# Iota, exponents and keys read from PSUM, and a u-weighted one-hot made by ScalarE, in a five-layer graph kernel

## The chip, the cores and the metric

The kernel runs on one core of a Trainium2 chip. The metric is the device time of one execution in microseconds (us), the median of three runs.

## The reference

A graph has 6,250 nodes with 64 features and 200,000 edges sorted by destination. All is float32. Five message-passing layers follow each other, with residual layer norms between groups of them:

- an attention layer with edge features: a score per edge from source, destination and edge features, a softmax over the edges of each destination, and a weighted sum of messages;
- two dot-product attention layers with 4 heads of 16 features, again with a softmax per destination;
- two spline layers with two knots: `msg = (1 - u) * Z0[src] + u * Z1[src]`, summed over the edges of a destination, divided by their count, plus `x @ lw + b`, then relu. `u` is one number per edge;
- a last layer that sums values taken at the destination into the source nodes.

## The kernel before, in words

**Tiling.** Edges are cut into 1616 tiles of 128 (edges on partitions), padded so that a tile's destinations lie in one block of 128 nodes (49 blocks). Eight tiles make a chunk (`CH`), 202 chunks a pass. Sixteen chunks make a super-step (`SUPER` = 128 tiles); a pass has 13, the last with 10 chunks.

**A pass.** A projection (TensorE, evacuated by DVE: `evac_*`, L1059 to L1089) makes a node table in DRAM. GpSimd then gathers source rows: `gather` (L518) issues one indirect DMA per tile (L524), each for 128 rows of 65, 64, 64, 128 or 128 floats by pass, into 16 slots (attention) or 4 (spline). SyncE loads the indices of a chunk (`load_idx`, L408) once the slot's last reader has freed it: DVE by `r_dve`, ScalarE by `r_act`. In GpSimd's queue nothing but these gathers stands.

**Attention passes** (one edge-feature, "ef"; two dot). A super-step has three parts. *Score part*: DVE makes a one-hot of node against edge (L1094, bf16 rows against `iotaP`), TensorE multiplies (L778/L779 for ef, L783 for dot), DVE adds or multiplies the gathered rows in (L1113, L1122) and reduces; ScalarE (dot) copies the rows into `big`. *Middle*: the segment maximum by scans, the exponent on ScalarE (L626), its transposes (L809), a copy into `S` (L630), and a correction factor (L814, L1215). *Aggregation*: for each chunk DVE makes the one-hot of edge against node `hot` (L1100: `iotaF` against `relC`, both in SBUF), copies the exponents into `msg` (L1223), and multiplies rows with them (L1225, one instruction per head); TensorE adds eight products (`add_chunk`, L742) into the PSUM accumulator, opened and closed by seven zero matmuls (L728, L732). `hot` and `msg` have two buffers each; `b_free` gives them back. L1237 adds the accumulator to SBUF.

**Spline passes.** There is no super-step. `linear` (L1246) makes, for each chunk, the one-hot, then three products and sums of the gathered 128-float rows with `invC` (1 - u) and `uC` (L1254, L1257, L1261); TensorE adds eight products of 65 columns.

**Final stage.** For each chunk DVE makes a node one-hot (L1094), compares keys with keys (`same`, L1335), finds the first of equal keys in a tile (L1341, L1344 to L1350), and GpSimd adds rows to DRAM tables by 8 indirect DMAs (L542) of 128 rows. Chunks alternate between two buffers.

The order is that of loops on each engine with semaphores between them; no planner is involved. A few lines of it:

```
for r in range(CH):
    pool.indirect_dma_start(slot(kind, j)[:, r, :], None, table, ...).then_inc(g_row[j], 16)   # L524
V.tensor_tensor(hot..., iotaF[:, :]..., relC[:, ds(k0, CH)]..., ALU.is_equal)                     # L1100
link(V.tensor_tensor(accS4, accS4, accP, ALU.add))   # L1237, accP is PSUM
```

## Time and profile before

| what | value |
|---|---|
| runs | 15031.65, 15015.09, 15019.85 us; median 15019.85 |
| profiled execution: span | 15013.8 us |
| busy: PE, PEld, DVE, ACT, POOL | 8143.6, 7485.6, 5527.0, 988.4, 11103.7 us |
| share of the span | 54%, 50%, 37%, 7%, 74% |
| granted TensorE clock, in each of 40 slices | 5 tenths of full speed (1.2 GHz) |
| DMA, mean | 58 GB/s |

The profiled execution has no separate device time in the listing; its span, from first to last instruction, is 15013.8 us, 6.05 us under the median of the runs. POOL is GpSimd, ACT is ScalarE, DVE is VectorE, PE is TensorE's matmul and PEld its weight load. A busy share is an average over stages; the idle time of an engine that isn't the bottleneck costs nothing. In the trace one float32 matmul appears as two records.

### The profile page before, as it was taken

The page shows a single profiled execution, that of the slowest core. Times are in us where ns is not written, and L with a number is a line of the kernel's source. Part 1 is how long each engine was busy: PE and PEld are TensorE (multiplying, and loading weights), DVE is VectorE, ACT ScalarE, POOL GpSimd, SP SyncE. Part 2 cuts the span into 40 slices and gives each one's busy share as a digit, 9 for nine tenths or more (in the row PEclk, how much of TensorE's full clock was granted, in tenths as well). Part 3 has the DMA queues.
Part 4 walks back from the last instruction along what each step waited for, and adds up shares of the span by engine and source line. Part 5 has one row for each costly group of instructions (what it writes and reads, how often), then busy time and mean ns, then how long its engine had stood idle before and what let it go on. Part 6 is the DMA issues. An engine that isn't in the chain of part 4 may idle for free.

```text
span 15013.8 us, 155978 instructions
## 1 busy us (share of the span) xinstructions
PE 8143.6 (54%) x36062; PEld 7485.6 (50%) x36063; DVE 5527.0 (37%) x10201; ACT 988.4 (7%) x2824; POOL 11103.7 (74%) x9743
## 2 busy tenths in 40 slices
PE   3988886666666566666433333433333444444442
PEld 3777776566656556666433333333333444444442
DVE  2333333444445344444422222322222333333333
ACT  1111111000000000000000000000000000000000
POOL 4777773777776677777477777577777588888885
PEclk5555555555555555555555555555555555555555
DMA  4333331122221222222111111111111344444444
GB/s 135 70 70 74 77 77 37 43 50 50 49 48 35 50 47 46 46 46 48 41 50 50 50 50 50 47 50 50 50 50 50 57 68 70 68 69 69 68 70 109
DMA packets 950561, 874.97 MB, mean 58 GB/s; under 512 B 565876, under 2 KB 686786, under 8 KB 946364
## 3 DMA queue, kind: packets, MB, share of 16 engines
q0 software_dynamic: 492512, 427.63, 17.8%
q1 hardware_dynamic: 457947, 446.42, 10.3%
q14 instruction: 92, 0.75, 0.0%
q8 instruction: 10, 0.16, 0.0%
HBM read 778.23 MB, written 95.05 MB: 58 GB/s over the span
## 4 chain that ended last, share of the span: by engine, by line
POOL 68%; issue 21%; PE 4%; DMA 3%; DVE 2%; SPq 0%; POOLq 0%; ACT 0%; DVEq 0%; ACTq 0%
POOL ring L524 39%; POOL sums L542 14%; POOL linN L524 11%; POOL hN L524 3%; DMA sums<-ring,idxb 2%; PE acc L742 2%; PE acc L716 1%; PE acc L709 0%; DMA big<-sums 0%; PE acc L778 0%; PE acc L783 0%; DMA relrow<-rel_d 0%; POOL big L511 0%; DVE hN L1362 0%; PE acc L732 0%
## 5 line engine op out<-in xcount | busy, mean ns | idle before, releaser
L524 POOL DMA_INDIRECT ring<-tab,idxb x5728 | 6195.4, 1082 | 2434.0 <-issue 1744.1
L742 PE MATMUL acc<-msg,hot 128*128 128x65 f32 (+1 forms) x16160 | 3429.9, 408 | 2879.6 <-DVE msg L1261 2840.1
L742 PEld LDWEIGHTS acc<-msg,hot 128*128 128x128 f32 x16160 | 3337.5, 319 | 2995.6 <-issue 2995.4
L542 POOL DMA_INDIRECT sums<-ring,idxb x1616 | 2588.9, 1602 | 603.8 <-issue 439.6
L524 POOL DMA_INDIRECT linN<-tab,idxb x1776 | 1728.0, 973 | 541.3 <-issue 541.3
L783 PE MATMUL acc<-dstN,hot 128*128 x6464 | 1452.0, 423 | 857.0 <-DVE hot L1094 856.1
L783 PEld LDWEIGHTS acc<-dstN,hot 128*128 128x128 f32 x6464 | 1400.8, 331 | 924.3 <-issue 923.6
L849 PE MATMUL acc<-dstN,hot 128*128 x3232 | 741.5, 424 | 1639.9 <-DVE hot L1094 1639.9
L849 PEld LDWEIGHTS acc<-dstN,hot 128*128 128x128 f32 x3232 | 704.7, 331 | 1676.7 <-issue 1676.7
L1100 DVE TENSOR_TENSOR hot<-iotaF,relC 128x1024 f32<-128x1024 f32 x1010 | 1234.1, 1222 | 675.9 <-PE acc L742 651.6
L1254 DVE TENSOR_TENSOR msg<-ring,invC 128x512 f32<-128x512 f32 x404 | 279.7, 692 | 3039.3 <-DMA ring<-tab,idxb 3039.3
L778 PE MATMUL acc<-rhsE,efs 64*128 64x65 f32 x3232 | 1104.5, 442 | 185.8 <-DVE S L1115 70.1
L1094 DVE TENSOR_SCALAR hot<-relrow,iotaP 128x1024 f32<-128x1024 bf16 (+1 forms) x808 | 564.1, 702 | 1208.3 <-DMA relrow<-rel_d 1154.4
L778 PEld LDWEIGHTS acc<-rhsE,efs 64*128 64x128 f32 x3232 | 800.5, 306 | 221.0 <-issue 124.5
L1350 DVE CAST idxb<-Fm 128x8 int32<-128x8 f32 x202 | 38.2, 189 | 1950.8 <-DMA sums<-ring,idxb 1950.8
L860 PE MATMUL acc<-ring,big 128*128 128x64 f32 x3232 | 731.3, 421 | 0.0
L860 PEld LDWEIGHTS acc<-ring,big 128*128 128x128 f32 x3232 | 713.6, 333 | 0.0
L524 POOL DMA_INDIRECT hN<-tab,idxb x576 | 546.5, 949 | 175.5 <-issue 175.5
L1225 DVE TENSOR_TENSOR msg<-big,S 128x128 f32 (+1 forms) x1818 | 497.3, 328 | 0.0
L604 ACT COPY efs<-efs 64x128 f32 (+1 forms) x1616 | 341.3, 292 | 1601.1 <-DVEq L1117 1446.2
L1122 DVE SCALAR_TENSOR_TENSOR Fm<-acc,linN 128x512 f32<-128x512 f32 x148 | 102.1, 690 | 619.0 <-DMA linN<-tab,idxb 588.4
L779 PE MATMUL acc<-dstN,hot 128*128 x1616 | 303.4, 188 | 0.0
(234 smaller groups left out, 5046.4 us busy)
## 6 DMA issues: line engine op xcount, KB each, us to landing
relrow<-rel_d SPq DMA_DIRECT2D x808, 256.0 KB
ring<-keyR_d SPq DMA_DIRECT2D x202, 512.0 KB, 4.7
ring<-tab,idxb POOLq DMA_INDIRECT x5728, 2.5
efs<-eft_dram SPq DMA_DIRECT2D x202, 256.0 KB
linN<-tab,idxb POOLq DMA_INDIRECT x1776
sums<-ring,idxb POOLq DMA_INDIRECT x1616, 3.2
sums<-linN SPq DMA_DIRECT2D x16, 1568.0 KB, 17.5
big<-sums SPq DMA_DIRECT2D x16, 1568.0 KB, 7.0
```

Source lines behind the costliest of these rows:

```text
L524: pool.indirect_dma_start(slot(kind, j)[:, r, :], None, table, bass.IndirectOffsetOnAxis(ap=idxb[:, j, r:r + 1], axis=0)).then_inc(g_row[j ...
L542: pool.indirect_dma_start(sums_d[j * CH + r], bass.IndirectOffsetOnAxis(ap=idxb[:, j, r:r + 1], axis=0), sums_out[:, j, r * D:(r + 1) * D] ...
L604: ins = A.copy(ef[:, j % 2, r, :], efRF[:, j % 2, ds(at[r], P)])
L742: ins = T.matmul(accF[:, ds(at[r], cols)], hot[:, j % 2, r * P:(r + 1) * P], rhs(r), start=False, stop=False)
L778: T.matmul(d[:, 0:65], ef[:, j, st, :], rhsE[:, :], start=True, stop=True)
L779: ins = T.matmul(d[:, 65:68], hotB[:, j, st * P:(st + 1) * P], dstB[:, ds(o * 2, 3)], start=True, stop=True)
L783: ins = T.matmul(d, hot[:, j % 2, st * P:(st + 1) * P], dstN[:, ds(o, D)], start=True, stop=True)
L849: ins = T.matmul(acc[:, j, r * D:(r + 1) * D], hot[:, j, r * P:(r + 1) * P], dstN[:, ds(o, D)], start=True, stop=True)
L860: ins = T.matmul(acc[:, 2 + j, r * D:(r + 1) * D], same[:, j, r * P:(r + 1) * P], h_edge[:, j, r * D:(r + 1) * D], start=True, stop=True)
L1094: V.tensor_scalar(to[:, j % 2, :], relrow[:, j % 2, :], iotaP[:, 0:1], None, ALU.is_equal).then_inc(hot_rdy, 1)
L1100: V.tensor_tensor(hot[:, j % 2, :].rearrange("p (s n) -> p s n", n=P), iotaF[:, :].unsqueeze(1).to_broadcast([P, CH, P]), relC[:, ds(k0, C ...
L1225: ins = V.tensor_tensor(msg[:, j, :, q * w:(q + 1) * w], b[:, :, q * w:(q + 1) * w], ex[:, :, q:q + 1].to_broadcast([P, CH, w]), ALU.mult)
```

## The change

- A copy of `iotaF` lies in PSUM (`iotaS`), and L1100's one-hot reads it there.
- The exponents are transposed into PSUM (`exP`) and read there by DVE; ScalarE's copy into `S` is gone. `exP` holds half a super-step, so the aggregation runs in two halves: before chunk 8 TensorE transposes the second half, for which DVE waits (`x_rdy`). The products of all heads are one instruction.
- Spline passes: the table's rows are Z0, a one, and Z1 - Z0 (129 floats, `ZW`). TensorE multiplies gathered rows directly, first with the one-hot (65 columns), then with `uhot`, the one-hot scaled by u (64 columns). ScalarE makes `uhot` by eight scaled copies a chunk. DVE makes the one-hot only. A slot's index load waits for TensorE (`b_free`).
- Final stage: the keys of a chunk and the triangle mask `tri` are read from PSUM.
- The zero matmuls cover 476 columns instead of 512; W1 - W0 is formed once; the evacuation of the spline projection has two more copies per group.

```diff
@@ -127,10 +130,9 @@
-S = sb("S", [P, 4, P])
-R = sb("R", [P, 4, P])
-Fm = sb("Fm", [P, 4, P])
-Mx = sb("Mx", [P, 4, P])
+quads = sb("quads", [P, 4, 4, P])
+S, R, Fm, Mx = (quads[:, i, :, :] for i in range(4))
+uhot = quads[:, :, :, :].rearrange("p (j a) b c -> p j (a b c)", j=2)
...
...
@@ -206,6 +206,13 @@
+HALF = SUPER // 2
+exP = sm[:, 0:4 * HALF]
+iotaS = sm[:, 2 * P:3 * P]
+facP = sm[:, 3 * P:3 * P + 4]
+tri = sm[:, 0:P]
+keyP = sm[:, P:P + 2 * CH].rearrange("p (j s) -> p j s", j=2)
...
...
@@ -284,8 +292,8 @@
-TABS = [tab0, tab64[0], tab64[1], tab128[0], tab128[1]]
-WIDTH = {"ef": 65, "dot": D, "spline": 2 * D}
+TABS = [tab0, tab64[0], tab64[1], tabS[0], tabS[1]]
+WIDTH = {"ef": 65, "dot": D, "spline": ZW}
...
...
@@ -399,7 +407,7 @@
     relse = {"ef": [("r_dve", r_dve)], "dot": [("r_dve", r_dve), ("r_act", r_act)],
-             "spline": [("r_dve", r_dve)]}[kind]
+             "spline": [("b_free", b_free)]}[kind]
...
...
@@ -625,16 +635,25 @@
-            for q in range(pairs):
-                a.wait_ge(tr_rdy, t_tr.next())
-                A.copy(S[:, q * 2:q * 2 + nb, :].rearrange("p h e -> p (h e)"),
-                       acc[:, q, 0:nb * P]).then_inc(tr_cp, 1)
...
+    else:
+        def weigh(k, j):
+            a.wait_ge(hot_rdy, t_hr.next())
+            for r in range(CH):
+                ins = A.activation(uhot[:, j, r * P:(r + 1) * P], hot[:, j, r * P:(r + 1) * P], ACT.Copy,
+                                   scale=uC[:, ds(k + r, 1)])
+            ins.then_inc(msg_rdy, 1)
+        with loop(a, CHUNKS // 2, [(t_hr, 2)]) as i:
+            for j in range(2):
+                weigh(i * (2 * CH) + j * CH, j)
...
...
@@ -725,24 +744,40 @@
     for b in range(GROUPS):
-        T.matmul(acc[:, b, :], zeroW[:, :], zeroM[:, :], start=True, stop=False)
+        T.matmul(acc[:, b, 0:USED], zeroW[:, :], zeroM[:, 0:USED], start=True, stop=False)
...
     for b in range(GROUPS):
-        ins = T.matmul(acc[:, b, :], zeroW[:, :], zeroM[:, :], start=False, stop=True)
+        ins = T.matmul(acc[:, b, 0:USED], zeroW[:, :], zeroM[:, 0:USED], start=False, stop=True)
...
+def add_rows(k0, j):
+    at = offsets(k0)
+    z = slot("spline", j)
+    pe.wait_ge(hot_rdy, t_hot.next())
+    pe.wait_ge(g_row[j], rows[j].next(CH * 16))
+    for r in range(CH):
+        T.matmul(accF[:, ds(at[r], D + 1)], hot[:, j % 2, r * P:(r + 1) * P], z[:, r, 0:D + 1],
+                 start=False, stop=False)
+    pe.wait_ge(msg_rdy, t_msg.next())
+    for r in range(CH):
+        ins = T.matmul(accF[:, ds(at[r], D)], uhot[:, j % 2, r * P:(r + 1) * P], z[:, r, D + 1:ZW],
+                       start=False, stop=False)
+    ins.then_inc(b_free, 1)
...
...
@@ -756,6 +791,14 @@
         grp = 4 if kind == "ef" else 8
         ng = CH // grp
         cols = D + heads
+        def exponents(half):
+            hold(pe)
+            at = slice(half * HALF, (half + 1) * HALF)
+            for q in range(heads):
+                ins = T.transpose(exP[:, q * HALF:(q + 1) * HALF], R[at, q, :], ident[at, at])
+            ins.then_inc(x_rdy, 1)
         def super_step(s, chunks):
...
@@ -804,36 +847,38 @@
             pe.wait_ge(e_rdy, t_e.next())
-            for q in range(pairs):
-                for k in range(nb):
-                    ins = T.transpose(acc[:, q, k * P:(k + 1) * P],
-                                      R[:, q * 2 + k, :], ident[:, :])
-                ins.then_inc(tr_rdy, 1)
+            exponents(0)
...
-            T.matmul(sm[:, 0:heads], hprev[0:heads, :], small4[0:heads, 4:4 + heads],
+            T.matmul(facP[:, 0:heads], hprev[0:heads, :], small4[0:heads, 4:4 + heads],
                      start=True, stop=True).then_inc(f_all, 1)
-            pe.wait_ge(tr_cp, t_tc.next(2 * pairs))
+            pe.wait_ge(tr_cp, t_tc.next(pairs))
             open_acc()
-            with loop(pe, chunks // 2, [(t_hot, 2), (t_msg, 2)]) as h:
-                for j in range(2):
-                    add_chunk(s * SUPER + (h * 2 + j) * CH, j,
-                              lambda r: msg[:, j, r, 0:cols], cols, True).then_inc(b_free, 1)
+            for half, n in ((0, HCH), (1, chunks - HCH)):
+                if half:
+                    exponents(1)
+                with loop(pe, n // 2, [(t_hot, 2), (t_msg, 2)]) as h:
+                    for j in range(2):
+                        add_chunk(s * SUPER + half * HALF + (h * 2 + j) * CH, j,
+                                  lambda r: msg[:, j, r, 0:cols], cols).then_inc(b_free, 1)
             close_acc()
...
+        use = USE[kind]
         open_acc()
-        with loop(pe, CHUNKS // 2, [(t_hot, 2), (t_msg, 2)]) as i:
-            for j in range(2):
-                add_chunk((i * 2 + j) * CH, j, lambda r: msg[:, j, r, 0:65], 65,
-                          True).then_inc(b_free, 1)
+        with loop(pe, CHUNKS // use, [(t_hot, use), (t_msg, use)] +
+                  [(rows[j], CH * 16) for j in range(use)]) as i:
+            for j in range(use):
+                add_rows((i * use + j) * CH, j)
+        for j in range(CHUNKS % use):
+            add_rows((CHUNKS // use * use + j) * CH, j)
         close_acc()
...
...
@@ -1002,10 +1047,12 @@
+link(V.tensor_copy(iotaS, iotaF[:, :]))
...
+link(V.tensor_tensor(rhs2[:, :, D:2 * D], rhs2[:, :, D:2 * D], rhs2[:, :, 0:D], ALU.subtract))
...
...
@@ -1070,14 +1117,17 @@
-        st = big[:, ds(g * (GB * 2 * D) + lo * 2 * D, n * 2 * D)]
+        st = big[:, ds(g * (GB * ZW) + lo * ZW, n * ZW)]
...
+            s4 = st.rearrange("p (a b w) -> p a b w", b=2, w=ZW)
             V.tensor_copy(lin.rearrange("p (a b w) -> p a b w", b=2, w=D), o4[:, :, :, 2 * D:])
-            V.tensor_copy(st.rearrange("p (a b w) -> p a b w", b=2, w=2 * D), o4[:, :, :, 0:2 * D])
+            V.tensor_copy(s4[:, :, :, 0:D], o4[:, :, :, 0:D])
+            V.tensor_copy(s4[:, :, :, D + 1:ZW], o4[:, :, :, D:2 * D])
         else:
             V.tensor_copy(lin, o[:, 0, 2 * D:])
-            ins = V.tensor_copy(st, o[:, 0, 0:2 * D])
+            V.tensor_copy(st[:, 0:D], o[:, 0, 0:D])
+            ins = V.tensor_copy(st[:, D + 1:ZW], o[:, 0, D:2 * D])
...
...
@@ -1098,7 +1148,7 @@
     v.wait_ge(b_free, t_b.next())
     V.tensor_tensor(hot[:, j % 2, :].rearrange("p (s n) -> p s n", n=P),
-                    iotaF[:, :].unsqueeze(1).to_broadcast([P, CH, P]),
+                    iotaS.unsqueeze(1).to_broadcast([P, CH, P]),
                     relC[:, ds(k0, CH)].unsqueeze(2).to_broadcast([P, CH, P]),
                     ALU.is_equal).then_inc(hot_rdy, 1)
...
@@ -1210,21 +1261,26 @@
-        v.wait_ge(tr_cp, t_tc.next(pairs))
+        v.wait_ge(x_rdy, t_x.next())
         v.wait_ge(f_all, t_fa.next())
-        link(V.tensor_scalar(fac[:, 0:heads], sm[:, 0:heads], 1.0, None, ALU.add))
+        link(V.tensor_scalar(fac[:, 0:heads], facP[:, 0:heads], 1.0, None, ALU.add))
         hold(v)
-        with loop(v, chunks // 2, [(t_b, 2)]) as h:
-            for j in range(2):
-                k = (h * 2 + j) * CH
-                one_hot_edges(s * SUPER + k, j)
-                b = big[:, ds(k * bw, CH * bw)].rearrange("p (s w) -> p s w", w=bw)
-                ex = S[:, 0:heads, ds(k, CH)].rearrange("p h s -> p s h")
-                V.tensor_copy(msg[:, j, :, D:D + heads], ex)
-                for q in hd:
-                    ins = V.tensor_tensor(msg[:, j, :, q * w:(q + 1) * w], b[:, :, q * w:(q + 1) * w],
-                                          ex[:, :, q:q + 1].to_broadcast([P, CH, w]), ALU.mult)
-                ins.then_inc(msg_rdy, 1)
+        for half, n in ((0, HCH), (1, chunks - HCH)):
+            if half:
+                v.wait_ge(x_rdy, t_x.next())
+                hold(v)
+            with loop(v, n // 2, [(t_b, 2)]) as h:
+                for j in range(2):
+                    e = (h * 2 + j) * CH
+                    k = e + half * HALF
+                    one_hot_edges(s * SUPER + k, j)
+                    b = big[:, ds(k * bw, CH * bw)].rearrange("p (s w) -> p s w", w=bw)
+                    ex = exH[:, :, ds(e, CH)].rearrange("p h s -> p s h")
+                    V.tensor_copy(msg[:, j, :, D:D + heads], ex)
+                    V.tensor_tensor(msg[:, j, :, 0:D].rearrange("p s (h w) -> p s h w", w=w),
+                                    b[:, :, 0:D].rearrange("p s (h w) -> p s h w", w=w),
+                                    ex.unsqueeze(3).to_broadcast([P, CH, heads, w]),
+                                    ALU.mult).then_inc(msg_rdy, 1)
...
...
@@ -1237,35 +1293,20 @@
-def linear(kind, li):
-    use = USE[kind]
+def linear():
     def chunk(k, j):
         one_hot_edges(k, j)
-        v.wait_ge(g_row[j], rows[j].next(CH * 16))
-        z = slot(kind, j)
-        m = msg[:, j % 2, :, 0:D]
-        V.tensor_tensor(m, z[:, :, 0:D], invC[:, ds(k, CH)].unsqueeze(2).to_broadcast([P, CH, D]),
-                        ALU.mult)
-        pv = (prod, prod2)[j % 2].rearrange("p (s w) -> p s w", w=D)
-        V.tensor_tensor(pv, z[:, :, D:2 * D],
-                        uC[:, ds(k, CH)].unsqueeze(2).to_broadcast([P, CH, D]),
-                        ALU.mult).then_inc(r_dve, 1)
-        v.wait_ge(r_dve, t_r.next())
-        V.tensor_tensor(m, m, pv, ALU.add).then_inc(msg_rdy, 1)
-    with loop(v, CHUNKS // use, [(t_b, use), (t_r, use)] +
-              [(rows[j], CH * 16) for j in range(use)]) as i:
-        for j in range(use):
-            chunk(i * (use * CH) + j * CH, j)
-    for j in range(CHUNKS % use):
-        chunk((CHUNKS // use * use + j) * CH, j)
+    with loop(v, CHUNKS // 2, [(t_b, 2)]) as i:
+        for j in range(2):
+            chunk(i * (2 * CH) + j * CH, j)
...
...
@@ -1294,15 +1335,16 @@
-link(V.tensor_scalar(invC[:, :], uC[:, :], -1.0, 1.0, ALU.mult, ALU.add))
-link(V.memset(msg[:, :, :, D:D + 1], 1.0))
+link(V.tensor_copy(iotaS, iotaF[:, :]))
...
+    ones_z = big[:, 0:BLOCKS * ZW].rearrange("p (b w) -> p b w", w=ZW)[:, :, D:D + 1]
+    link(V.memset(ones_z, 1.0))
...
...
@@ -1330,11 +1372,13 @@
         one_hot_nodes(j, hot)
+        link(V.tensor_copy(keyP[:, j, :], key))
         v.wait_ge(l_key[j], keyT[j].next(16))
         v.wait_ge(t_rdy, t_t.next())
         V.tensor_tensor(same[:, j, :].rearrange("p (s e) -> p s e", e=P),
                         keyrow[:, j, :].rearrange("p (s e) -> p s e", e=P),
-                        key.unsqueeze(2).to_broadcast([P, CH, P]), ALU.is_equal).then_inc(same_rdy, 1)
+                        keyP[:, j, :].unsqueeze(2).to_broadcast([P, CH, P]),
+                        ALU.is_equal).then_inc(same_rdy, 1)
         v.wait_ge(same_rdy, t_same.next())
...
```

## Rows read from the trace of the kernel before

**Rows 1.** The profile's page, chain that ended last: share of the span by engine.

```profile
POOL 68%; issue 21%; PE 4%; DMA 3%; DVE 2%; SPq 0%; POOLq 0%; ACT 0%; DVEq 0%; ACTq 0%
```

**Rows 2.** Windows, first to last gather of four stages: us, busy by engine, clock, DMA.

```profile
198.50:2377.90 2179.40, 1883.62 (x8093) 1602.83 (x8093) 776.81 (x1903) 347.80 (x1642) 1687.08 (x1616) 0.52 0.34 73
2570.50:4797.90 2227.40, 1455.10 (x6617) 1358.71 (x6618) 1013.47 (x2245) 158.12 (x284) 1735.13 (x1616) 0.52 0.22 48
7307.50:9455.90 2148.40, 737.88 (x3216) 701.08 (x3216) 627.08 (x804) 0.00 (x0) 1656.08 (x1616) 0.50 0.20 50
11804.20:14885.90 3081.70, 1418.64 (x6410) 1382.07 (x6409) 1012.96 (x1598) 234.59 (x401) 2588.93 (x1616) 0.50 0.46 68
```

**Rows 3.** Instructions of L524: forms with ns min/median/max, first and last start.

```profile
L524 POOL DMA_INDIRECT ring<-tab,idxb x5728: 938/944/2641, 198.5 to 11692.2; - x198
```

**Rows 4.** Timeline of a spline chunk, all engines: start us, us, engine, what.

```profile
8499.62 0.69 DVE L1254 TENSOR_TENSOR msg<-ring,invC 128x512 f32<-128x512 f32 x1 [7.51 <-DMA ring<-tab,idxb]
...
8501.56 1.22 DVE L1100 TENSOR_TENSOR hot<-iotaF,relC 128x1024 f32<-128x1024 f32 x1
...
8501.78 3.67 PE L742 MATMUL acc<-msg,hot 128*128 128x65 f32 x16 [7.00 <-DVE msg L1261]
8502.04 1.55 POOL L524 DMA_INDIRECT ring<-tab,idxb  x1 [0.30 <-issue]
```

**Rows 5.** Timeline around L1237 (second dot pass), DVE and POOL.

```profile
5165.55 3.62 DVE L1237 TENSOR_TENSOR accS<-accS,acc 128x3332 f32<-128x3332 f32 x1 [6.92 <-PE acc L732]
...
5166.96 0.94 POOL L524 DMA_INDIRECT ring<-tab,idxb  x1 [0.30 <-issue]
```

**Rows 6.** The page's costliest groups: count, busy us, mean ns, idle before.

```profile
L604 ACT COPY efs<-efs 64x128 f32 (+1 forms) x1616 | 341.3, 292 | 1601.1 <-DVEq L1117 1446.2
```

**Rows 7.** Windows of one dot super-step: score part, then aggregation.

```profile
4233.20:4332.00 98.80, 58.06 (x256) 55.68 (x256) 34.01 (x49) 10.58 (x17) 75.40 (x77) 0.50 0.30 69
...
4351.50:4410.60 59.10, 54.19 (x261) 51.63 (x260) 35.49 (x96) 0.00 (x0) 48.05 (x37) 0.54 0.11 21
```

**Rows 8.** Chain that ended last, end of the first dot pass: start us, us.

```profile
4711.43 44.49 PE acc L742 x208
```

**Rows 9.** Timelines of the middle: edge-feature pass (first three), dot pass (last).

```profile
1237.93 0.47 PE L809 MATMUL acc<-ident,R 128*128 128x128 f32 x1 [2.19 <-ACT R L626]
...
1240.41 1.22 DVE L1100 TENSOR_TENSOR hot<-iotaF,relC 128x1024 f32<-128x1024 f32 x1 [0.58 <-DVE fac L1215]
...
1242.46 0.47 PE L742 MATMUL acc<-msg,hot 128*128 128x65 f32 x1
...
3460.92 1.12 PE L809 MATMUL acc<-ident,R 128*128 128x128 f32 x4 [5.26 <-ACT R L626]
```

**Rows 10.** Edge-feature pass: end of a score part on PE and DVE; its waits.

```profile
1392.08 0.69 PE L778 MATMUL acc<-rhsE,efs 64*128 64x65 f32 x2 [1.99 <-DVE S L1115]
...
1397.83 0.19 PE L779 MATMUL acc<-dstN,hot 128*128 x1
...
1391.52 0.43 DVE L1113 TENSOR_TENSOR big<-acc,hN 128x260 f32<-128x260 f32 x1 [2.64 <-DMA hN<-tab,idxb]
...
1401.45 0.43 DVE L1113 TENSOR_TENSOR big<-acc,hN 128x260 f32<-128x260 f32 x1 [9.01 <-DMA hN<-tab,idxb]
...
DVE big L1113 <- DMA hN<-tab,idxb: 127.7, 24, 9.1
```

**Rows 11.** Final stage: instructions of L542, and a timeline with two long writes.

```profile
L542 POOL DMA_INDIRECT sums<-ring,idxb x1616: 1542/1542/2227, 11804.2 to 14884.2; - x180
...
12522.04 0.75 DVE L1094 TENSOR_SCALAR hot<-relrow,iotaP 128x1024 f32<-128x1024 bf16 x1
12522.46 1.75 POOL L542 DMA_INDIRECT sums<-ring,idxb  x1 [0.30 <-DVE idxb L1350]
...
12524.08 1.23 DVE L1341 TENSOR_TENSOR big<-big,Fm 128x1024 f32<-128x1024 f32 x1 [0.15 <-DVE big L1335]
...
12524.51 2.21 POOL L542 DMA_INDIRECT sums<-ring,idxb  x1 [0.31 <-issue]
```

More of the change, by code:

```diff
@@ L461, in _ @@
                         load_idx(m, m % use)
-                for name, _ in relse:
+                for name in ("r_dve", "r_act") if kind == "dot" else ("r_dve",) if kind == "ef" else ():
                     free[name].next(CHUNKS)
+                free["b_free"].next(CHUNKS)
                 dots.next({"ef": 2, "dot": 1, "spline": 0}[kind] * CHUNKS)
@@ L744, in add_chunk @@
                 return ins
+            def add_rows(k0, j):
[6 more added lines that the diff above has]
+                             start=False, stop=False)
+                pe.wait_ge(msg_rdy, t_msg.next())
+                for r in range(CH):
+                    ins = T.matmul(accF[:, ds(at[r], D)], uhot[:, j % 2, r * P:(r + 1) * P], z[:, r, D + 1:ZW],
+                                   start=False, stop=False)
+                ins.then_inc(b_free, 1)
+            for j in range(SLOTS):
+                rows[j].next(3 * (SUPERS - (j >= LAST)) * CH * 16)
             for li, (kind, heads) in enumerate(PASSES):
@@ L877, in link @@
                 v.wait_ge(dve, chain.next())
[L879 removed]
+            t_b, t_d, t_tc, t_x, t_mT, t_sT, t_fe, t_fa, t_ar = (Tally() for _ in range(9))
             t_r = Tally(SLOTS)
```

27 lines of the change are left out of this document (14 added, 13 removed).

## The prediction

> **What bounds the kernel now.** I read the chain that ended last first: it is 68% GpSimd (POOL) and 21% "issue" [rows 1]. The reader is to see that no other engine has more than 4% of it, however busy it is on average.
>
> Next I read the busy times by stage, from a stage's first gather to its last [rows 2]. Each stage has 1616 indirect DMAs, one per tile of 128 edges and eight per chunk. In the first spline pass POOL is busy 1656.08 of 2148.4 us; the remaining 492.3 us is 0.3047 us for each gather, which the trace calls "issue". A gather's median is 0.944 us and its longest is 2.641 [rows 3]. So the floor of a pass is 1616 x (0.944 + 0.3047) = 2017.9 us, or 9.99 us a chunk, and what lies above it is gathers that lasted longer than 0.944. That excess is 1687.08 - 1525.5 = 161.6 us in the edge-feature pass, 209.6 in the first dot pass and 130.6 in the first spline pass; the second dot and spline passes repeat this within 1 us. In the final stage the shortest and median write is 1.542 us, and the excess is 2588.93 - 2491.9 = 97.1 us.
>
> Then I asked what is beside a long gather. In a spline chunk one of eight is long: 1.55 us, begun at 8502.04, while the one-hot of L1100 ran from 8501.56 to 8502.78 [rows 4]. The gather began 0.74 us before that instruction ended and took 0.61 more. L1100 reads both inputs from SBUF. The counter-example is L1237, 3.62 us with one input in SBUF and one in PSUM; the gather that starts at 5166.96, beneath it, lasts 0.94 [rows 5]. Its operand order (SBUF first, PSUM second) is that of three rewritten instructions. So the two-SBUF-input instructions hold the gathers up, and a PSUM operand frees them.
>
> The Trainium skill speaks against this. "SBUF — State Buffer", section "Who interferes with whom", infers that tensor_tensor takes only the shared pair's read interface while descriptor generation needs the write interface, so such an instruction would not delay a gather. By that rule the sum below would be nil; the trace's 0.61 us differs, and I go by the trace.
>
> **The change part by part.** *Spline passes.* Three SBUF-only products per chunk leave DVE, and the one-hot reads iota from PSUM. All excess goes: 130.6 us a pass. PE gets 16 steps a chunk instead of 8. At 3.67 us for eight [rows 4] that is 7.3 us, still under the 9.99 us of POOL. ScalarE's eight scaled copies are not in the trace: as eight of L604's copies (0.292, half as many partitions) they would take 2.3 us a chunk [rows 6]; below 9.99 even at three times that. They wait for the one-hot; with two buffers, (1.2 + 2.3 + 7.3)/2 = 5.4 us a chunk. An index load waits for PE to free slot n-4 instead of DVE. That is at most some 8 us later, against nearly three chunks (30 us) before POOL needs the slot, so it costs nothing. Only the pass's last chunk shows the change: rows to first matmul took 2.16 us, then 3.67 (8499.62 to 8501.78 [rows 4]); now 7.3 follow at once, so +1.5. Net 129 a pass, 258 for two. The gather of 516-byte rows isn't in the trace; I take 0.944 because the passes of 260, 256 and 512 bytes share that median. Below it there is no reason for a gain; above, the nearest row is the final stage's 1.542, kept as a rival. The evacuation has two more copies per group, 28 in all, beneath PE's next transposes; at 0.69 each [rows 4] they would cost 19 us without cover. I take 1 and keep 19 for the range.
>
> *Dot passes.* A super-step (16 chunks) has a score part, a middle and an aggregation. In the score part 77 gathers cost 75.40 us, 2.7 over 0.944 each; in the aggregation 37 cost 48.05, 13.1 over [rows 7]. The first excess comes from L1094, which the change leaves. Over a pass that is 13 x 2.7 = 35, so the removable part is 209.6 - 35 = 174.6, or 14.5 per aggregation (12 have gathers under them). The twelfth doesn't pay: the chain after chunk 191 no longer runs through POOL but through PE, whose 208 records take 44.49 us [rows 8]. So 11 x 14.5 = 160. On that end stretch the new boundary counts. DVE can't build chunk 8's messages until PE has finished chunk 7 and transposed the second half of the exponents. Priced by the middle: transposes 1.12 for four (0.47 for one), 0.58 until the one-hot starts, 2.05 from its start to PE's [rows 9], so 3.75 us, less 0.25 for the smaller transposes and the missing copy of S in the middle: 3.5, twice. Elsewhere POOL covers it, since PE is busy only 58.06 of the score part's 98.80 us [rows 7]. The four products become one, on an engine that waits for PE there: nothing. Net 153 a pass, 306 for two.
>
> *Edge-feature pass.* Here 161.6 us of excess is mostly not to be had, because PE is next. In the super-step shown PE idles only 1.99 us before its last chunk and then runs through to 1398.02; DVE waits 2.64 and 9.01 us for the last two chunks' gathers and ends the part at about 1402.4 [rows 10]. Without gather waits it would end at 1398.0 - 2.0 + 0.9 = 1396.9, so the slack is 5.5. Waits for hN total 127.7 us over 12 super-steps, 10.6 each, against 11.65 in this one: mean slack 4.5. The boundary costs 0.47 + 0.58 + 2.05 = 3.1 in each. Net 1.4 x 11 = 15, less 3 in the last: 12 us. POOL will then be ahead and stop at full slots, which costs nothing.
>
> *Final stage.* L1335 and L1341 lose their second SBUF input; L1094 keeps its form. Every other chunk has two long writes, 1.75 beside the end of L1094 and 2.21 beside L1341 [rows 11]. The second kind goes. The first stays: 0.2 here and up to 0.35, some 0.28 x 101 = 28 us. The copy of the keys is one short DVE instruction per chunk on an engine that then waits for DMA: nothing. Net 69.
>
> **Sum.** 258 + 306 + 12 + 69 = 645, less 1 for evacuation and 1 for set-up copies: 643. The profiled span is 15013.8; the runs' median, 15019.85, lies 6.05 above it, which I take as what lies around the span. 15013.8 - 643 + 6.05 = 14377 us.
>
> **Rivals.** *Wide rows cost POOL (slower).* Place: the 3232 spline gathers. For it: a 516-byte row is the first over 512 bytes. Against: 256, 260 and 512 cost alike. At 1.542 us each adds 0.598, 1933 us, and the time is 14377 + 1933 = 16310. It decides from 0.199 us a gather (643 / 3232), a duration of 1.14. Chance 0.04.
>
> *The stretch isn't the operands' (no gain).* A gather could be held by something that coincides with the one-hot, PE's start or an index load; then the excess stays and only the boundary and the end stretches remain, about 10 to 30 us: 15020 to 15050. Against: L1237. This is also what the Trainium skill's inference leads to. Chance 0.03.
>
> *PE or the scaled copies become the bound in the spline passes.* If a chunk took PE 10.3 us instead of 7.3, the gain there would fall from 258 to about 130: 14505. Against: eight steps take 3.67. Chance 0.05.
>
> *The boundary hides or grows.* If it costs nothing, the edge-feature pass gains 50 instead of 12 and the dot ends 14 more: 14325. If it costs 5 us, that pass gives up another 23, and the dot ends 6: 14406. Chance 0.08, half each.
>
> **How the numbers follow.** The forecast has 0.80. Its own width: dot residual of L1094 +-15, final stage -40 (if L1094 falls on more gathers) to +28, uncovered evacuation -19, edge-feature pass +-25. Range 14315 to 14460, which takes in the boundary cases and leaves out the first three rivals, 0.12. The measurement can tell about 0.2%, 30 us, from no change. Faster: 0.80 + 0.08 + 0.05 = 0.93; same 0.03; slower 0.04.
>
> **What the profile after would show.** Right if: every gather of the spline passes is within a few ns of 0.944 and those passes take about 2018 us from first to last gather; no gather in the dot aggregations is long, and the rest beside L1094 are; L1100 still takes 1.22; the edge-feature pass is about as long as before with POOL idle inside it, waiting for indices; one PE gap of about 3 us stands in the middle of each aggregation; the final writes are long only beside L1094. Wrong if gathers under the new one-hot are still 1.5 us, if spline gathers rise above 1 us, or if PE or ScalarE has no idle time in the spline passes.

## The result and the profile after

The changed kernel takes 14405.1 us (median of 4 runs, 14388.14 to 14407.2) against 15025.75 (15015.09 to 15037.37, 4 runs): a ratio of 0.9587, 95% interval 0.9573 to 0.96. The profiled execution took 14407.2 us for a span of 14405.4, so 1.8 us lie around the span.

First the page of the changed kernel: busy time of each engine, then the chain that ended last, by engine (to be held against [rows 1]).

```profile
PE 9604.5 (67%) x42643; PEld 8970.4 (62%) x42644; DVE 4742.9 (33%) x8010; ACT 1948.7 (14%) x5991; POOL 10275.8 (71%) x9743
...
POOL 57%; issue 19%; PE 17%; DVE 3%; DMA 3%; SPq 0%; POOLq 0%; ACT 0%; DVEq 0%; ACTq 0%
```

POOL went from 11103.7 to 10275.8 us with the same number of gathers and writes. It is still first in the chain, but PE now has 17% of it where it had 4%. The windows from first to last gather say where. Their columns are those of [rows 2]; here the two dot and the two spline passes stand one after the other.

```profile
198.10:2294.80 2096.70, 1834.73 (x7715) 1567.76 (x7716) 738.20 (x1828) 335.94 (x1588) 1534.00 (x1616) 0.51 0.36 75
2585.20:4644.20 2059.00, 1459.88 (x6592) 1371.29 (x6592) 964.48 (x1655) 146.87 (x260) 1566.50 (x1616) 0.51 0.23 51
4796.00:6849.10 2053.10, 1452.07 (x6596) 1363.08 (x6597) 967.74 (x1657) 133.51 (x249) 1560.60 (x1616) 0.52 0.23 51
7028.60:9045.90 2017.30, 1423.96 (x6432) 1387.26 (x6432) 244.98 (x200) 491.69 (x1610) 1524.77 (x1616) 0.50 0.25 53
9136.60:11153.80 2017.20, 1424.09 (x6432) 1387.23 (x6432) 244.97 (x200) 491.01 (x1608) 1524.66 (x1616) 0.50 0.25 53
11265.30:14278.30 3013.00, 1418.53 (x6409) 1381.89 (x6408) 1074.82 (x1797) 234.89 (x401) 2520.07 (x1616) 0.50 0.47 69
```

I measure a part of the program from the first gather of one stage to the first gather of the next. With the window starts of [rows 2] and of these rows, and the spans:

| part | before | after | difference | forecast |
|---|---|---|---|---|
| edge-feature pass (and set-up) | 2570.5 | 2585.2 | +14.7 | -12 |
| two dot passes | 4737.0 | 4443.4 | -293.6 | -306 |
| two spline passes | 4496.7 | 4236.7 | -260.0 | -258 |
| final stage | 3209.6 | 3140.1 | -69.5 | -69 |
| span | 15013.8 | 14405.4 | -608.4 | -643 |

The forecast of the span has 2 us less gain than its parts, for the evacuation and the set-up copies.

The length of a window misleads for the edge-feature pass. From first to last gather it is 83 us shorter than in [rows 2], yet the next stage starts 15 us later: POOL runs ahead, and PE, whose products fill the chain there, sets the end.

The gathers themselves, by form (ns shortest, median, longest), as in [rows 3]:

```profile
L533 POOL DMA_INDIRECT ring<-tabS,idxb x3232: 940/944/961, 7028.5 to 11152.6; - x191
...
L533 POOL DMA_INDIRECT linN<-tab,idxb x1776: 940/944/1473, 278.2 to 6847.8; - x198
```

None of the 3232 spline gathers, of 516 bytes a row, lasts longer than 961 ns. In the dot passes some still do.

A spline chunk of the changed kernel in time, to be held against [rows 4]:

```profile
8002.15 3.62 PE L775 MATMUL acc<-ring,quads 128*128 128x64 f32 x16
...
8005.91 1.22 DVE L1150 TENSOR_TENSOR hot<-sm,relC 128x1024 f32<-128x1024 f32 x1 [8.70 <-PE acc L775]
...
8006.01 0.94 POOL L533 DMA_INDIRECT ring<-tabS,idxb  x1 [0.30 <-issue]
...
8007.27 2.44 ACT L650 ACTIVATE quads<-hot,uC 128x128 f32<-128x128 f32 x8 [7.48 <-DVE hot L1150]
...
8008.70 3.67 PE L771 MATMUL acc<-ring,hot 128*128 128x65 f32 x16 [2.93 <-DMA ring<-tabS,idxb]
```

The gather at 8006.01 begins 1.12 us before the one-hot ends and takes 0.94. The one-hot takes 1.22 as before. PE has 3.67 + 3.62 = 7.29 us in a chunk (forecast 7.3) and idles 2.93, and the eight scaled copies take 2.44 (forecast 2.3). Neither engine is near the bound.

### The profile page after: what moved, and what is told of

The parts are those of the page before. It is cut to its first block, busy times and chain, and to the rows that moved or that the text cites. A ratio compares the mean times of both kernels' runs of the same rounds, so it can differ in the third digit from the quotient of the medians.

```text
span 14405.4 us, 172375 instructions
## 1 busy us (share of the span) xinstructions
PE 9604.5 (67%) x42643; PEld 8970.4 (62%) x42644; DVE 4742.9 (33%) x8010; ACT 1948.7 (14%) x5991; POOL 10275.8 (71%) x9743
## 4 chain that ended last, share of the span: by engine, by line
POOL 57%; issue 19%; PE 17%; DVE 3%; DMA 3%; SPq 0%; POOLq 0%; ACT 0%; DVEq 0%; ACTq 0%
POOL ring L533 31%; POOL sums L551 15%; POOL linN L533 8%; PE acc L821 6%; PE acc L760 6%; POOL hN L533 3%; DMA sums<-ring,idxb 2%; PE acc L822 1%; PE acc L735 1%; PE acc L728 0%; DVE accS L1293 0%; DMA big<-sums 0%; PE acc L751 0%; PE acc L747 0%; PE acc L826 0%
## 5 line engine op out<-in xcount | busy, mean ns | idle before, releaser
L533 POOL DMA_INDIRECT ring<-tabS,idxb x3232 | 3049.6, 944 | 1255.1 <-issue 984.5
L533 POOL DMA_INDIRECT ring<-tab,idxb x2496 | 2372.3, 950 | 1398.2 <-issue 756.5
L1150 DVE TENSOR_TENSOR hot<-sm,relC 128x1024 f32<-128x1024 f32 x1010 | 1236.3, 1224 | 4473.3 <-PE acc L775 3527.0
L771 PE MATMUL acc<-ring,hot 128*128 128x65 f32 x6464 | 1483.4, 421 | 1203.2 <-DMA ring<-tabS,idxb 1203.2
L771 PEld LDWEIGHTS acc<-ring,hot 128*128 128x128 f32 x6464 | 1409.3, 331 | 1278.4 <-issue 1278.4
L760 PEld LDWEIGHTS acc<-msg,hot 128*128 128x128 f32 x9696 | 2024.4, 326 | 157.4 <-issue 157.2
L760 PE MATMUL acc<-msg,hot 128*128 128x68 f32 (+1 forms) x9696 | 2042.6, 413 | 114.6 <-DVE msg L1280 108.8
L775 PE MATMUL acc<-ring,quads 128*128 128x64 f32 x6464 | 1461.5, 421 | 0.0
L775 PEld LDWEIGHTS acc<-ring,quads 128*128 128x128 f32 x6464 | 1427.6, 334 | 0.0
L650 ACT ACTIVATE quads<-hot,uC 128x128 f32<-128x128 f32 x3232 | 987.2, 387 | 3061.1 <-DVE hot L1150 3061.1
L1144 DVE TENSOR_SCALAR hot<-relrow,iotaP 128x1024 f32<-128x1024 bf16 (+1 forms) x808 | 565.4, 703 | 1310.0 <-DMA relrow<-rel_d 1256.5
```

Of the source, the lines that this page charges most:

```text
L650: ins = A.activation(uhot[:, j, r * P:(r + 1) * P], hot[:, j, r * P:(r + 1) * P], ACT.Copy, scale=uC[:, ds(k + r, 1)])
L760: ins = T.matmul(accF[:, ds(at[r], cols)], hot[:, j % 2, r * P:(r + 1) * P], rhs(r), start=False, stop=False)
L771: T.matmul(accF[:, ds(at[r], D + 1)], hot[:, j % 2, r * P:(r + 1) * P], z[:, r, 0:D + 1], start=False, stop=False)
L775: ins = T.matmul(accF[:, ds(at[r], D)], uhot[:, j % 2, r * P:(r + 1) * P], z[:, r, D + 1:ZW], start=False, stop=False)
L1144: V.tensor_scalar(to[:, j % 2, :], relrow[:, j % 2, :], iotaP[:, 0:1], None, ALU.is_equal).then_inc(hot_rdy, 1)
L1150: V.tensor_tensor(hot[:, j % 2, :].rearrange("p (s n) -> p s n", n=P), iotaS.unsqueeze(1).to_broadcast([P, CH, P]), relC[:, ds(k0, CH)].un ...
```

## The experiments

In the table each part is worked out as above, from the starts of the windows of each kernel's own profiled execution. Ratios are to the runs of the kernel before on the same chip. Beside the changed kernel that one took 15025.75 us, beside the next four 14994.42, beside the four from `iota_keys` to `rel_tensor` 14991.88, beside the last three 15030.73. So medians and spans of different groups carry a difference of up to 0.26% that isn't the kernels'; across groups the ratios are to be compared. The profiled execution of `iota_only` was the slowest of its four, so its parts add up to 25 us more than its median run would.

| kernel | median | ratio, interval | edge-feature | dot x2 | spline x2 | final |
|---|---|---|---|---|---|---|
| change | 14405.1 | 0.9587, 0.9573 to 0.96 | 2585.2 | 4443.4 | 4236.7 | 3140.1 |
| iota_only | 14400.97 | 0.96, 0.9584 to 0.9616 | 2537.3 | 4434.1 | 4245.1 | 3207.9 |
| spline_sbuf_iota | 14608.51 | 0.9742, 0.9726 to 0.9758 | 2570.0 | 4438.1 | 4464.6 | 3134.5 |
| ef_whole | 14345.97 | 0.9565, 0.9549 to 0.9581 | 2537.2 | 4436.8 | 4235.8 | 3137.4 |
| wide_zero | 14381.57 | 0.959, 0.9574 to 0.9606 | 2574.5 | 4432.3 | 4237.0 | 3134.9 |
| iota_keys | 14342.52 | 0.9569, 0.9553 to 0.9585 | 2532.0 | 4429.4 | 4239.1 | 3137.4 |
| whole_wide | 14346.7 | 0.9572, 0.9556 to 0.9588 | 2530.9 | 4437.1 | 4236.0 | 3136.3 |
| rel_scalar | 14348.17 | 0.957, 0.9554 to 0.9586 | 2535.6 | 4434.4 | 4235.9 | 3140.3 |
| rel_tensor | 14276.36 | 0.9522, 0.9507 to 0.9538 | 2549.3 | 4375.0 | 4236.1 | 3114.7 |
| ef_quarters | 14485.42 | 0.9636, 0.9621 to 0.9651 | 2662.5 | 4448.1 | 4237.5 | 3143.0 |
| rel_mixed | 14268.14 | 0.9493, 0.948 to 0.9506 | 2534.4 | 4381.0 | 4236.6 | 3114.3 |
| keys_mixed | 14275.91 | 0.9498, 0.9485 to 0.9511 | 2530.8 | 4372.8 | 4255.5 | 3115.0 |

**Is it the operands?** `spline_sbuf_iota` takes the changed kernel and gives the one-hot of the spline passes its second operand in SBUF again.

```diff
-def one_hot_edges(k0, j):
+def one_hot_edges(k0, j, io=iotaS):
...
-    one_hot_edges(k, j)
+    one_hot_edges(k, j, iotaF[:, :])
```

> The kernel after, but in the spline passes alone the one-hot reads iota from SBUF again. Theory port: one gather in eight is long again; the one-hot now starts when PE frees the buffer, so the overlap is 0.3 to 1.1 us, 0.5 in the mean, 404 chunks: 14405 + 200 = about 14600 us (14530 to 14800). Rival coincidence: no change, 14405 us, since PE, ScalarE and the index loads do the same as in the kernel after.

The spline passes grew by 227.9 us and nothing else did. Its timeline:

```profile
7998.90 1.22 DVE L1150 TENSOR_TENSOR hot<-iotaF,relC 128x1024 f32<-128x1024 f32 x1 [9.81 <-PE acc L775]
7998.96 1.99 POOL L533 DMA_INDIRECT ring<-tabS,idxb  x1 [0.30 <-issue]
...
8009.98 0.94 POOL L533 DMA_INDIRECT ring<-tabS,idxb  x1 [0.30 <-issue]
8009.98 1.25 DVE L1150 TENSOR_TENSOR hot<-iotaF,relC 128x1024 f32<-128x1024 f32 x1 [9.86 <-PE acc L775]
8011.22 0.94 POOL L533 DMA_INDIRECT ring<-tabS,idxb  x1 [0.30 <-issue]
```

The gather at 7998.96 begins with 1.16 us of the one-hot still to come and lasts 1.05 longer; in [rows 4] 0.74 to come gave 0.61. The one at 8009.98, begun with the one-hot and not under it, lasts 0.94. Over both passes 234 of the 3232 gathers are longer than 1 us. Each began 0.05 us or more after the start of a one-hot and lasts longer by what was left of it, less 0.12 to 0.13. The 168 that began between 0.41 us before a one-hot and 0.04 after its start are none of them longer by more than 0.01. This disagrees with what the Trainium skill infers in "SBUF — State Buffer", section "Who interferes with whom"; by it this kernel would have equalled the changed one. The coincidence rival falls.

**Which part brings the gain?** `iota_only` is the kernel before with only the edge one-hot's column numbers in PSUM; `iota_keys` adds the final stage's mask and keys.

```diff
+iotaS = sm[:, 2 * P:3 * P]
...
+link(V.tensor_copy(iotaS, iotaF[:, :]))
...
-                iotaF[:, :].unsqueeze(1).to_broadcast([P, CH, P]),
+                iotaS.unsqueeze(1).to_broadcast([P, CH, P]),
```

> The kernel before with one part of the change alone: L1100 reads iota from PSUM. Theory port (a DVE instruction with two SBUF inputs delays a gather that starts beneath it, a PSUM operand frees it): the spline passes lose nearly all of their 130 us of excess each although their three products stay, since those were beside no gather's start; the dot aggregations lose 0.6 to 0.7 us a chunk of 0.9, about 110 us a pass; the edge-feature pass has no boundary and gains up to its slack, 50 us; the final stage stays. Together 15020 - 520 = about 14500 us. Rival coincidence (PE's start or an index load holds the gather, not the operands): 15020 us, gathers of 1.55 us in every spline chunk.

> The kernel before, with three operands in PSUM and nothing else: the column numbers of the edge one-hot, and in the final stage the mask and the keys. The exponents, ScalarE's copies of them and the three products of the spline passes stay. If the gathers are held up by these operands alone, this keeps the gain of the column numbers alone (14401 at 14994 before) and adds the 69 of the final stage: 14331 at 14994 before, a ratio of 0.955 to 0.957, as good as the whole change or better. If the exponents in PSUM or the two one-hots of the spline passes carry a part of their own, it stays above the changed kernel, at a ratio of 0.96 or more.

My expectation for the first was too high by some 100 us. One operand in PSUM gives the dot passes 302.9 and the spline passes 251.6, as much as the whole change within 10. That agrees with the trace of the kernel before: its gathers and writes last 947 us longer in all than their medians, and 743 of these lie on gathers begun beneath this one-hot. With the keys the rest of the gain is there too, 70.5 in the final stage, and the ratio is 0.9569 (0.9553 to 0.9585) against 0.9587 for the whole change. Exponents in PSUM and the second one-hot carry no part of the gain that these ratios can tell; by the windows the spline passes of `iota_only` are 8.4 us longer than those of the changed kernel, with 12 us more of excess. The three DVE products of a spline chunk, all from SBUF, hardly hold a gather up, and the timeline of `iota_only` shows why:

```profile
8004.77 0.68 DVE L1259 TENSOR_TENSOR Fm<-ring,uC 128x512 f32<-128x512 f32 x1
8005.33 0.95 POOL L525 DMA_INDIRECT ring<-tab,idxb  x1 [0.30 <-issue]
8005.49 0.69 DVE L1263 TENSOR_TENSOR msg<-msg,Fm 128x512 f32<-128x512 f32 x1
8006.10 1.22 DVE L1102 TENSOR_TENSOR hot<-sm,relC 128x1024 f32<-128x1024 f32 x1
8006.58 0.95 POOL L525 DMA_INDIRECT ring<-tab,idxb  x1 [0.30 <-issue]
```

The products follow the landing of a gather, so they keep a fixed place between its successors: here a gather begins when 0.12 us of L1259 is left. L1263 begins after the gather and costs it nothing. The next one begins beneath the one-hot, which reads PSUM.

**What happened in the edge-feature pass?** `ef_whole` transposes the exponents of this pass at once (one head fits), so the boundary between the halves is gone; `ef_quarters` cuts the aggregation in four. In `ef_quarters` the exponents of the later quarters aren't those of the kernel; the instructions differ only in the count and size named.

```diff
+part = SUPER if heads == 1 else HALF
...
-for half, n in ((0, HCH), (1, chunks - HCH)):
+for half, n in ((0, chunks),) if heads == 1 else ((0, HCH), (1, chunks - HCH)):
```

> The kernel after, with the exponents of the edge-feature pass (one head, 128 columns) transposed whole, so that its aggregation has no boundary. Theory PE-bound (that pass is bound by PE once POOL is faster, and each boundary adds a gap of 2.9 us and a transpose of 0.4): 12 x 3.3 = 40 us less, 14365 us, and up to 35 us less again if the granted clock rises in its aggregations as it did before. Rival POOL-bound (the pass waits for gathers as before, the boundary is hidden): 14405 us.

> The changed kernel with the ef aggregations cut in four pieces and not two (three boundaries in a super-step, two in the last one): 25 more boundaries than the changed kernel. One piece gave 48 of the ef stage back for 12 boundaries fewer, 4.0 each, where the trace shows a gap of 2.9 and a transpose of 0.4. If a boundary costs what the trace shows of it, 3.3, and the rest of the 4.0 is a rise of the granted clock that was lost once in a super-step, the ef stage grows from 2467 by 82 to 2549, and the ratio is 0.9642. If every boundary costs 4.0, it grows by 100 to 2567, a ratio of 0.9654. If the gap hides behind other work when the pieces are small, it grows by less than 40. No other stage moves.

Both came out near what was expected: the pass lost 48.0 us and gained 77.3. The ratios of `ef_whole` and of the changed kernel overlap, so the 48.0 rests on the windows. On the chip of `ef_whole` the pass with the boundary took 2570.0 and 2574.5 (`spline_sbuf_iota`, `wide_zero`), which makes 33 and 37. From the start of one aggregation to the next, both at 0.50, it is 174.15 us in the changed kernel and 170.9 in `ef_whole`: 39 of the 48 are the boundary, and some 6 are two aggregations of `ef_whole` at a higher clock. In the changed kernel's timeline the boundary looks like this:

```profile
1272.66 0.37 PE L800 MATMUL sm<-ident,quads 64*128 64x64 f32 x1
1273.63 1.23 DVE L1150 TENSOR_TENSOR hot<-sm,relC 128x1024 f32<-128x1024 f32 x1 [5.59 <-PE sm L800]
...
1275.66 1.11 PE L760 MATMUL acc<-msg,hot 128*128 128x65 f32 x4 [2.63 <-DVE msg L1280]
```

From the transpose's start to the next product it is 3.00 us, where the prediction priced 3.1. So the boundary isn't what was missed. Windows of single aggregations of this pass, from the first zero matmul to the last, show what was (third column from the right: granted clock). The kernel before:

```profile
371.20:431.80 60.60, 60.56 (x271) 56.47 (x271) 30.76 (x51) 3.36 (x16) 49.33 (x38) 0.50 0.15 26
545.50:605.90 60.40, 60.40 (x271) 56.42 (x270) 30.68 (x51) 3.37 (x16) 49.12 (x38) 0.50 0.15 26
...
720.30:776.30 56.00, 54.27 (x271) 49.44 (x270) 30.59 (x51) 3.36 (x16) 45.33 (x36) 0.59 0.15 26
892.70:950.40 57.70, 56.58 (x271) 51.93 (x270) 30.72 (x51) 3.36 (x16) 46.73 (x37) 0.56 0.15 26
...
1239.50:1296.80 57.30, 56.32 (x271) 51.70 (x270) 30.60 (x51) 3.36 (x16) 46.62 (x36) 0.56 0.15 26
```

The changed kernel:

```profile
371.20:435.00 63.80, 61.14 (x272) 56.69 (x271) 30.48 (x51) 3.36 (x16) 48.26 (x52) 0.50 0.18 31
...
1242.20:1305.80 63.60, 60.97 (x272) 56.71 (x271) 30.48 (x51) 3.36 (x16) 48.05 (x52) 0.50 0.18 31
1416.20:1479.80 63.60, 60.97 (x272) 56.71 (x271) 30.48 (x51) 3.36 (x16) 48.06 (x52) 0.50 0.18 31
```

And `spline_sbuf_iota`, whose edge-feature pass has the same instructions as the changed kernel's:

```profile
1242.50:1305.90 63.40, 60.72 (x272) 56.66 (x271) 30.48 (x51) 3.36 (x16) 47.86 (x52) 0.51 0.17 31
...
1762.10:1822.50 60.40, 56.67 (x272) 52.01 (x271) 30.39 (x51) 3.36 (x16) 45.77 (x49) 0.56 0.16 32
```

Within one kernel an aggregation takes some 3 us less where the clock averages 0.56 and not 0.50, and 4.5 less at 0.59; it is then at 2.4 GHz for a part of the time. Before, 8 of the 12 aggregations (the thirteenth, shorter one left out) show 0.56 or 0.59, in the changed kernel none. Their sum is 698.9 us before and 763.6 after: 64.7 more, of which 12 boundaries of 3.2 (the difference of a 0.50 window of the two kernels, 63.8 - 60.6) make 38 and the clock the other 26. The rest of the pass gave 64.7 - 14.7 = 50 back, the 4.5 x 11 of the prediction.

These two sums aren't independent, as the starts of the windows show. From one start to the next the kernel before takes 174.5 us where the aggregation stayed near 0.50 (371.2 to 545.5, for one) and 172.8 where the clock rose (720.3 to 892.7), so a rise was worth 1.7 us and not 3.2: outside the aggregation the super-step takes 114.1 us in the first case and 115.6 in the second, where its score part waits longer for gathers (9.1 to 9.8 us for `hN` in the three super-steps of the first kind, 9.9 to 12.0 in the first five of the second). In the changed kernel this remainder is 110.5. At the same clock the gathers therefore gave 3.6 us a super-step back, not 4.5.

Is the lost clock a matter of the change? The pass with the same instructions in `spline_sbuf_iota` took 2570.0 and not 2585.2, and 5 of its 12 aggregations show 0.56: 5 x 3 = 15. So it differs from one execution to another (this one was on another chip, by the times of the kernel before; whether the chip plays a part wasn't tried). `wide_zero` and `whole_wide` make the zero matmuls 512 columns wide again, on the changed kernel and on `ef_whole`.

```diff
-USED = GB * AC
+USED = BANK
```

> The kernel after, with the zero matmuls at 512 columns again instead of 476. In the kernel before the granted clock rose to 2.4 GHz at the start of most aggregations of the edge-feature pass and those took 50 to 52 us; in the kernel after it doesn't and they take 58.1 where 54.9 and a boundary of 3.2 would be 58.1. Theory width (the wider matmuls ahead of the aggregation make the clock rise): that pass loses some 3 us in 11 super-steps and the dot ends a few, 14370 us. Rival timing (the clock depends on when the aggregation falls, and the super-step's period of 174.1 us keeps it there): 14405 us, plus 0.2 us for each of the 14 zero matmuls of a super-step that is not hidden, at most 10 us.

> The changed kernel with ef aggregations in one piece (ratio 0.9565) and the zero matmuls as wide as before (512 columns, where the change has 476). Theory: the ef pass is longer than forecast because the granted clock no longer rises where an aggregation starts, and the wide zero matmuls bring it back there: the ef stage, 2419 in one piece, falls by 10 to 40 to 2380 to 2410, the mean clock rises over 0.52, and the ratio is 0.954 to 0.9563. Rival: the width of the zero matmuls has nothing to do with it, and 7 x 36 more columns twice in a super-step cost some 3 us each: the ef stage stays at 2419 or grows to 2440.

The first shows 0.56 in 6 of 12 aggregations, the second a rise in 4 of 12. (In the first aggregation of `wide_zero` the column reads 1.00, as it does all the way from the start of that trace, but the 63.8 us are those of 0.50; I don't count it.) The pass of `wide_zero`, 2574.5, isn't shorter than the 2570.0 of `spline_sbuf_iota`, which has the narrow zero matmuls, a boundary and the same chip, and its ratio is that of the changed kernel. `ef_whole` with narrow ones shows 2, `iota_only`, with wide ones and no boundary, 2 as well, and `ef_quarters`, with narrow ones and three boundaries, 3. The pass of `whole_wide` is 6.3 us shorter than that of `ef_whole`, under the 10 to 40 of the theory, and the runs' ratios don't differ. The width doesn't bring the rises back as they were; what does decide them stays open. One profile a kernel isn't enough to count them.

**What holds the rest of the gathers?** After `ef_whole`, POOL is still busy 1563.08 and 1560.61 us in the dot passes, 35 to 38 over 1616 x 0.944 = 1525.5. The suspect is the node one-hot, L1144 of the changed kernel. `rel_scalar` reads its lane number from PSUM; `rel_tensor` also writes it as a two-tensor compare. Both build on `ef_whole`.

```diff
 # rel_scalar
-V.tensor_scalar(to[:, j % 2, :], relrow[:, j % 2, :], iotaP[:, 0:1], None,
+V.tensor_scalar(to[:, j % 2, :], relrow[:, j % 2, :], iotaQ, None,
...
 # rel_tensor
+V.tensor_tensor(to[:, j % 2, :], relrow[:, j % 2, :], iotaQ.to_broadcast([P, CH * P]),
```

> The changed kernel with ef aggregations in one piece (14346, ratio 0.9565), and in the node one-hot the lane number, a scalar per partition, read from PSUM. What is left of the gathers' stretch there is about 106 in all (12 in ef, 38 and 35 in the dot passes, 22 in the final stage), and nearly all of the DVE work that is left with both operands in SBUF is this compare of 753 ns. If any operand in PSUM frees the gathers, 14346 falls by 60 to 100, to 14245 to 14285, a ratio of 0.950 to 0.953. If the wide stream decides (128x1024 bf16, in SBUF as before), nothing changes: 0.956 to 0.957. The compare's own time of 753 ns may rise to 1224; DVE has the room.

> As the kernel with the scalar in PSUM, but the compare is written with two tensors: the row of numbers from SBUF, the lane number from PSUM, the same for all columns. It should take 1224 ns as the edge one-hot does, where the scalar form took 753. If the form with one stream from PSUM frees the gathers, the four stages lose 60 to 100 of 14346: 14245 to 14285, a ratio of 0.950 to 0.953. If the stretch at this compare is another thing than its operands, the ratio stays at 0.956 to 0.957. A loss of more than 10 would show that the 0.47 longer compare is on the path of the ef pass (807 chunks in all, 200 of them there).

The first changed nothing, the second took 71 us away (14346.2 to 14275.1 in span, both on one chip). The compare of `rel_scalar`, by tile (count, busy us, mean ns, idle before), and the window of its first dot pass:

```profile
L1148 DVE TENSOR_SCALAR hot<-relrow,sm 128x1024 f32<-128x1024 bf16 x606 | 468.6, 777 | 605.5 <-DMA relrow<-rel_d 560.8 <-issue 30.0 <-DVE accS L1298 14.6
```

```profile
2535.60:4587.90 2052.30, 1444.80 (x6576) 1354.22 (x6576) 963.83 (x1652) 147.25 (x260) 1559.91 (x1616) 0.52 0.21 51
```

The same two views of `rel_tensor`:

```profile
L1148 DVE TENSOR_TENSOR hot<-relrow,sm 128x1024 f32<-128x1024 bf16 x606 | 737.8, 1221 | 542.5 <-DMA relrow<-rel_d 498.5 <-issue 29.4 <-DVE accS L1298 14.5
```

```profile
2549.30:4569.80 2020.50, 1446.06 (x6575) 1358.12 (x6575) 1049.53 (x1651) 147.11 (x260) 1528.07 (x1616) 0.52 0.22 52
```

A compare that takes 57% longer on DVE makes the passes shorter: POOL falls to 1528.07, 2.6 over its floor. A scalar in PSUM doesn't help where the wide stream comes from SBUF. With it the compare has a single input in SBUF and holds the gathers all the same, so two SBUF inputs, as the prediction has it, are one way to hold them and not the only one. `rel_tensor` changes two things, the form of the instruction and the place of a wide operand; which of them frees the gathers wasn't tried apart.

The compare differs from the one-hot in one more point. In the changed kernel 128 gathers that began 0.12 to 0.46 us before it, with DVE idle, are longer too, by up to 0.39 us:

```profile
3040.66 1.33 POOL L533 DMA_INDIRECT linN<-tab,idxb  x1 [0.30 <-issue]
3041.11 0.75 DVE L1144 TENSOR_SCALAR hot<-relrow,iotaP 128x1024 f32<-128x1024 bf16 x1 [1.50 <-DMA relrow<-rel_d]
```

In the edge-feature pass the longer compare stands on the path: the pass takes 2549.3 us against the 2535.6 of `rel_scalar`, though 7 of its 12 aggregations show a risen clock against 3. Outside the aggregations a super-step takes 112.7 us against 110.6.

**The versions beyond both kernels.** `rel_mixed` is `rel_tensor` with the old compare in the edge-feature pass; `keys_mixed` is `iota_keys` with the same mixed compare.

```diff
+if to is hotB:
+    V.tensor_scalar(to[:, j % 2, :], relrow[:, j % 2, :], iotaP[:, 0:1], None,
+else:
+    V.tensor_tensor(to[:, j % 2, :], relrow[:, j % 2, :], iotaQ.to_broadcast([P, CH * P]),
```

> The changed kernel with ef aggregations in one piece and the node one-hot in two forms: in ef, which PE bounds, the scalar compare of before with a bfloat16 result (0.48); in the dot passes and the final stage, which the gathers bound, the two-tensor compare with the lane number from PSUM. The two-tensor form everywhere gave a span of 14275, with an ef stage of 2431 against 2417 to 2419. Expected: the ef stage back at 2419, the others at 2229, 2174, 2125, 2107, 3209: a span of 14263, a ratio of 0.951 to 0.952. If the 14 in ef are chance and not the longer compare, 14275 and 0.9522.

> The kernel before with the column numbers, the final stage's mask and keys, and the lane number in PSUM (the last one in the two-tensor compare of the dot passes and the final stage), and nothing else of the change: no exponents in PSUM, no second one-hot. If the operands are all that counts, its stages are those of the three operands alone (2414, 2258, 2200, 2127, 2108, 3232) less the gathers' rest there (42, 39 and 24): 14235 to 14265 in span, a ratio of 0.950 to 0.952, the same as the changed kernel with the same compare. If exponents and second one-hot carry something, it is 5 to 20 above that kernel.

Both beat the changed kernel by some 1%. `rel_mixed` has the lowest median, 14268.14, but the two intervals overlap. Its span of 14266.3 is what was expected within 4 us. That of `keys_mixed`, 14274.1, misses its range of 14235 to 14265 and lies 7.8 above `rel_mixed`, in the band of 5 to 20 that was to mean that the exponents or the second one-hot carry something of their own. The ratios can't tell that; the windows and the trace say what it is. `keys_mixed` is 18.9 us longer in the spline passes, where POOL is busy 1534.94 and 1536.00 us against 1524.63 and 1524.60: there 402 of its gathers begin beneath the second product, L1266, and carry 21 us of excess. It is 8.2 shorter in the dot passes and 3.6 in the edge-feature pass; the dot passes have no boundary there.

## Why the prediction held, and where it missed

The predicted 14377 us is 28 under the median, inside the range of 14315 to 14460. By its own steps:

- *The mechanism* (gathers held by DVE instructions with both inputs in SBUF) is shown for the one-hot of the edges, by undoing it in one stage (+227.9, all of it excess on gathers begun beneath that instruction) and by the operand alone (14994.42 to 14400.97 on one chip). As a rule it is too narrow: the compare of `rel_scalar`, with one input in SBUF, holds gathers too.
- *Spline passes*, 258: measured 260.0. The 516-byte rows cost nothing, so the slower rival falls. PE and ScalarE had the room that was worked out.
- *Final stage*, 69: measured 69.5. Its writes are long now only beside L1144.
- *Dot passes*, 306: measured 293.6. The residual beside L1144 was sized at 35 a pass; it is 41.0 in the first (1566.50 - 1525.5) and 35.1 in the second, which makes 6 of the 12.4. The boundaries were priced at 7 a pass. `keys_mixed` has none there and, with 8.0 us more of excess than `rel_mixed` on the same chip, takes 8.2 less for the two passes. As far as the boundaries are what differs, that is 8 a pass, another 2. The last 4 I don't assign; four kernels with the same instructions in these passes (the changed one, `spline_sbuf_iota`, `ef_whole`, `ef_quarters`) took 4436.8 to 4448.1 us.
- *Edge-feature pass*, -12: measured +14.7, 27 us off where 25 were allowed. This is the step that failed, in sign too. The boundary held (3.2 against 3.1). What it had wrong is the slack of 4.5 us a super-step, taken with the clock alike before and after. The kernel before ran part of 8 aggregations at the higher clock, the changed kernel of none: at 1.7 us each that made some 14 of the 27. The 4.5 was a mean over such super-steps, in which the waits for gathers are longer; at the same clock it is 3.6, which makes some 10 more (11 x 0.9). The last 3 are the boundary's 0.1 in each of 12 and a rest that I don't assign. Windows of several super-steps of the kernel before would have shown both.
- *Around the span*, 6.05: it is 1.8. I compared the span with the median of three runs; in every listed run the device time lies 1.8 to 1.9 above the span, so the profiled execution was evidently not that of the median; the nearest is that of 15015.09, 1.3 above. This put the forecast 4 us too high and offset a little of the rest: 14377 - 4.25 + 34.6 = 14407.4, the profiled execution's 14407.2.
- *The boundary* was priced right but its worth misjudged by the change: it costs 39 us in a pass that didn't need it, since one head's exponents fit in PSUM whole.

## What to carry to other kernels

If indirect DMAs set the time, compare their median with their mean by stage; if they differ, look at which vector instruction each long one began beneath, and give that instruction one wide operand in PSUM, even where it then runs longer, unless it lies on the path itself, as in the edge-feature pass. Do this operand by operand before rebuilding anything around it: here one copy of 128 columns did nearly all that a new data path was meant to do. Freed time goes to the next engine, and there read the granted clock of each repetition, not of one.
